# The first normalisation's inverse deviation on ScalarE and VectorE instead of GpSimd

## The diff under test

GpSimd's list loses `rstd` of the first chunk's first normalisation. ScalarE's list begins with a new `deviation_first`, the square root of variance plus epsilon, and VectorE's gets `inverse_first`, the reciprocal of that, ahead of `norm1`. The decay's exponential becomes a piece of its own behind `deviation_first`, and in `constants` the wait for it moves down, to the first operation that uses it.

```diff
@@ GpSimd, start=
-                (rstd, FIRST, 0), (mix_weights_before, 0), (retention_decay,), (rstd, SECOND, 0), (negated_mean, SECOND),
+                (mix_weights_before, 0), (retention_decay,), (rstd, SECOND, 0), (negated_mean, SECOND),
@@ ScalarE
-            act.wait_ge(ld_small, 16)
-            act.activation(wdec[:], cols[:, 0, :], ACT.Exp).then_inc(s_exp_w, 1)
             act.wait_ge(s_ident16, 1)
+
+            def deviation_first():
+
+                act.wait_ge(s_norm[0], norm_at(FIRST, "mean"))
+                act.activation(ve[0][FIRST.p][0:FIRST.n], mv[0][FIRST.p][0:FIRST.n, 1:2], ACT.Sqrt,
+                               bias=eps[0:FIRST.n, 0:1]).then_inc(s_norm[0], 1)
+
+            def decay_weight():
+
+                act.wait_ge(ld_small, 16)
+                act.activation(wdec[:], cols[:, 0, :], ACT.Exp).then_inc(s_exp_w, 1)
@@ ScalarE, start=
-                (evac_first, 0), (evac_first, 1), (scaled_first, 1, 0), ...
+                (deviation_first,), (decay_weight,), (evac_first, 0), (evac_first, 1), (scaled_first, 1, 0), ...
@@ VectorE, constants
-                dve.wait_ge(s_exp_w, 1)
                 dve.tensor_scalar(nfirst[:], cols[:, 1, :], -1.0, None, ALU.mult)
                 dve.tensor_scalar(bgh[:], cols[:, 6, :], 0.5, None, ALU.mult)
+                dve.wait_ge(s_exp_w, 1)
                 dve.tensor_scalar(wdec[:], wdec[:], -1.0, None, ALU.mult).then_inc(s_wdec, 1)
@@ VectorE
+            def inverse_first():
+
+                dve.wait_ge(s_norm[0], norm_at(FIRST, "eps"))
+                dve.reciprocal(rs[0][FIRST.p][0:FIRST.n], ve[0][FIRST.p][0:FIRST.n]).then_inc(s_norm[0], 1)
@@ VectorE, start=
-                (stats1, FIRST), (unmixed,), (norm1, dve, FIRST), (constants,), (mixed_first, 0), (mixed_first, 1),
+                (stats1, FIRST), (unmixed,), (inverse_first,), (norm1, dve, FIRST), (constants,), (mixed_first, 0), (mixed_first, 1),
```

More of the change, by code:

```diff
@@ L816, in _ @@
             run(step, start=[
-                (evac_first, 0), (evac_first, 1), (scaled_first, 1, 0), (scaled_first, 1, 1), (scaled_first, 2, 0),
+                (deviation_first,), (decay_weight,), (evac_first, 0), (evac_first, 1), (scaled_first, 1, 0), (scaled_first, 1, 1), (scaled_first, 2, 0),
                 (scaled_first, 2, 1), (mix_weights_now, 0), (evac_k, FIRST), (norm1_second,),
```

## The program it belongs to

```python
def _layernorm(x, axis=-1, eps=1e-05):
    m = jnp.mean(x, axis=axis, keepdims=True)
    v = jnp.var(x, axis=axis, keepdims=True)
    return (x - m) / jnp.sqrt(v + eps)

xk = x * time_mix_k + xx * (1.0 - time_mix_k)     # xx: x, one step back; the same for xv, xr
k = jnp.einsum('btc,dc->btd', xk, W_key)          # the same for v, r
w = -jnp.exp(time_decay)
wkv = _wkv(w, time_first, k, v)                   # scan over time
...
x = x + _L0_attn_ref(_layernorm(x), ...)          # sublayer 1
x = x + _L0_xattn_ref(_layernorm(x), ctx, ctx, ...)   # sublayer 2: retention and a tanh recurrence over 128 steps
x = x + _L0_ffn_ref(_layernorm(x), ...)           # sublayer 3: quantised feed-forward
```

## The kernel as it stood

| | before |
|---|---|
| time, median of 3 runs (lowest to highest) | 166.53 us (164.85 to 166.54) |
| profiled execution: time, span of its slowest core | 164.78 us, 163.0 us |
| spans of the eight cores | 162.4 to 163.0 us |
| busy: TensorE, VectorE, ScalarE, GpSimd | 93%, 77%, 51%, 36% |
| granted TensorE clock, mean of each core | 0.996 to 1.000 |
| first recurrence matmuls on the chain of waits | from 26.37 us |
| ScalarE's Exp of the decay | 0.20 us, from 3.04 us |

### Its profile

How to read it: one execution, slowest core, us unless ns; L and a number is a source line. 1 busy time by engine, 2 the same in 40 slices (tenths; PEclk the granted TensorE clock), 3 DMA queues, 4 the chain that set the end, 5 groups by cost and what they waited for, 6 DMA issues and landing times.

```text
span 163.0 us, 5728 instructions; the slowest of 8 cores (162.4 to 163.0 us)
## 1 busy us (share of the span) xinstructions
PE 151.0 (93%) x2247; PEld 119.6 (73%) x2247; DVE 125.9 (77%) x532; ACT 83.5 (51%) x301; POOL 58.1 (36%) x143
## 2 busy tenths in 40 slices
PE   0599779999999999999999999999999999999982
PEld 0497366986798988878998997769976676656641
DVE  5779858898886699998987999895765367774692
ACT  3666546667866776746345653324262433133741
POOL 5633673144256477561281863020213100000300
PEclk9999999999999999999999999999999999999999
DMA  3999980000000000000000000000000000000000
GB/s 63 254 324 344 328 313 25 0 6 0 4 6 0 4 0 6 0 4 0 6 4 0 4 0 4 32 4 2 4 0 4 6 32 4 0 6 0 32 0 32
DMA packets 3338, 7.57 MB, mean 46 GB/s; under 512 B 496, under 2 KB 1648, under 8 KB 2928
## 3 DMA queue, kind: packets, MB, share of 16 engines
q1 hardware_dynamic: 3312, 7.22, 14.2%
HBM read 6.69 MB, written 0.52 MB: 44 GB/s over the span
## 4 chain that ended last, share of the span: by engine, by line
PE 79%; DVE 8%; ACT 4%; DMA 3%; issue 2%; POOL 1%; SPq 1%; DVEq 0%; ACTq 0%; POOLq 0%
PE ps_rec L1257 23%; PE ps_rec L1278 16%; PE ps_rec L1283 10%; PE ps_a L1336 9%; PE ps_rec L1426 3%; PE ps_x L1296 3%; DMA xin<-in_x 3%; PE ps_gu L1474 3%; PE ps_x L1302 2%; PE ps_f L1302 2%; PE ps_x L1514 1%; DVE amh L1157 1%; PE ps_rec L1397 1%; DVE rec L1039 1%; PE ps_gu L1483 1%
## 5 line engine op out<-in xcount | busy, mean ns | idle before, releaser
L1257 PE MATMUL ps_rec<-warm 128*128 128x376 f16 (+1 forms) x235 | 64.3, 346 | 0.0
L631 ACT ACTIVATE ps_ring<-ps_rec 128x8 f32<-128x8 f32 x127 | 20.6, 163 | 56.6 <-PE ps_rec L1283 55.9
L1278 PEld LDWEIGHTS ps_rec<-gs_hi,a_hi 128*128 128x128 f16 x508 | 31.7, 96 | 17.6 <-DVE gs_hi L858 14.4
L1278 PE MATMUL ps_rec<-gs_hi,a_hi 128*128 128x4 f16 x508 | 42.8, 169 | 0.2
L1278 PE MATMUL ps_rec<-gs_hi,a_lo 128*128 128x4 f16 x508 | 41.3, 167 | 0.0
L858 DVE SCALAR_TENSOR_TENSOR gs_hi<-tau,ps_ring 128x8 f16<-128x8 f32 x127 | 21.2, 167 | 18.8 <-ACT ps_ring L631 16.7
L1278 PEld LDWEIGHTS ps_rec<-gs_hi,a_lo 128*128 128x128 f16 x508 | 32.8, 97 | 0.0
L1283 PE MATMUL ps_rec<-gs_lo,a_hi 128*128 128x4 f16 x508 | 32.7, 169 | 0.0
L862 DVE TENSOR_TENSOR_SCAN gs_lo<-ps_ring,gs_hi 128x24 f16<-128x24 f32 x127 | 26.3, 207 | 4.3
L1257 PEld LDWEIGHTS ps_rec<-warm 128*128 128x128 f16 x235 | 20.2, 97 | 7.5
L1283 PEld LDWEIGHTS ps_rec<-gs_lo,a_hi 128*128 128x128 f16 x508 | 21.3, 97 | 0.0
(11 more groups left out here) (238 smaller groups left out, 280.0 us busy)
## 6 DMA issues: line engine op xcount, KB each, us to landing
w_in<-in_gate SPq DMA_DIRECT2D x1, 1024.0 KB, 10.2
w_in<-in_up SPq DMA_DIRECT2D x1, 1024.0 KB, 12.6
w_in<-in_down SPq DMA_DIRECT2D x1, 1024.0 KB, 15.8
xin<-in_x SPq DMA_DIRECT2D x4, 128.0 KB, 10.2
cin<-in_ctx SPq DMA_DIRECT2D x1, 512.0 KB, 7.0
out<-ot SPq DMA_DIRECT2D x4, 128.0 KB, 1.8
wk<-in_wk SPq DMA_DIRECT2D x1, 256.0 KB, 3.3
wv<-in_wv SPq DMA_DIRECT2D x1, 256.0 KB, 4.6
```

The costliest lines, as they stand in the source:

```text
L631: act.activation(state, halves(ps_rec[s.p], s)[:, :, k * B:(k + 1) * B], ACT.Tanh, scale=1.0 / PRE_SCALE).then_inc(s_state, 1)
L1257: pe.matmul(spare[:, 0:w], warm[:, 0:P], warm[:, 0:w], start=not add, stop=True, skip_group_check=add)
L1278: pe.matmul(out(m), w[:, k2, m * P:(m + 1) * P], gs_hi[q][:, :, k2, 2], start=False, stop=False, skip_group_check=True)
```

## On the chip

New time over old: 1.0066, so slower.

| | before | after |
|---|---|---|
| time, median of 20 runs (lowest to highest) | 164.97 us (164.70 to 166.54) | 166.12 us (165.97 to 166.32) |
| ratio after / before, 95% interval | | 1.0066 (1.0053 to 1.0078) |
| spans of the eight cores in the profiled execution | 162.4 to 163.0 us | 163.8 to 164.5 us |

The change makes the kernel 0.66% slower, 1.15 us by the medians. Of the three runs of before that were known ahead of the prediction (median 166.53 us) two were unusually high ones; over 20 runs the median is 164.97 us.

A forecast was written before the change was run, and what follows sets the result against it. The prediction took the set-up to be bound by the second chunk's input and normalisation, unedited. VectorE's order eats the 0.43 us gain and slack covers delays, so the path's sum is 0.0 us: 166.4 us, between 164.9 and 166.9.

The forecast's parts named there:

- the sum for ScalarE's list: Set-up ahead of the recurrence: after the root, one table load, then the decay's exponential; 3.68 + 1.28 + 0.20 = 5.16 us.
- the strongest way to a slower kernel: Exponential's table load late or doubled, x_mix slips over 1 us, slack used up: about 167.3 us; over 1% slower: 0.05.
- the slack: Before the first exponential: its difference is ready at 10.48 us, ScalarE held until 11.15; 0.6 us covers some tenths of delay.
- a start of the recurrence set by the second chunk's input: Waits run from that input (about 7.8 us) through statistics, root and normalising into the exponentials at 11.15 us, none edited.
- eat the gain there: VectorE's wdec starts at 5.2, not 4.83, constants end at 6.12; x_mix starts at 6.12 to 6.2, before 6.14.
- the forecast of no change: Whole kernel: sum on the path 0.0 us; within 1% of the time before, chance 0.90.
- The hand-over itself: First chunk's normalisation through small ScalarE (0.20) and VectorE (0.16) operations: xn starts near 3.93 us, 0.43 us earlier.
- such a gain meets the second chunk's path: At the first exponential: a gain coming through would still wait, ScalarE being held by the second chunk's xn until 11.15 us.

## Review

### Why the prediction was wrong

**The main cause.** ScalarE's first table load, 1.28 us, moved from 0.72 us, where it cost nothing, to behind the wait for the first chunk's statistics, so that it stands between mv (the chunk's mean and variance) and the normalised x. The recurrence then began 1.15 us later in the mean of the eight cores (27.33 against 26.18 us), which is the whole loss. With only one wait moved away from the square root, so that this load runs at 0.72 us again, the kernel took 165.18 us and its ratio to the one before was 1.0001 (0.9986 to 1.0016), where the change as made has 1.0066 (1.0053 to 1.0078). Everything else of the change, the second load too, was still in it.

**The step that failed first** was the sum for ScalarE's list: the root right after mv, one load of 1.28 us, then the decay's exponential. It counted the new load only, and left the old one at the start without looking at what orders it. Counted from mv's end, the normalisation of x (xn) was forecast to start after 0.52 us and the exponential to end after 1.75; on the slowest core after the change they came at 1.90 and 3.18 us (mv ended at 3.80, xn started at 5.70, the exponential ended at 6.98). The prediction did name a load taken late or doubled as the strongest way to a slower kernel, though for the exponential's load and not the root's, and priced it at 167.3 us with little weight. The time came to 166.12.

**The second failed step** was the slack: 0.6 us in front of the first of the attention's exponentials (bseg), and a start of the recurrence set by the second chunk's input, not the first chunk's normalisation. Both were read on core 4, one of the two cores with the largest span (163.0 us). There the second chunk's input came 0.23 us late, and GpSimd's negated mean took 0.60 us in place of 0.19, ending together with VectorE's scan of the first chunk (10.01 and 10.02 us): as the trace reads, most of the slack was tied to the first chunk's own work, which a delay moves along. On the other seven cores bseg started within 0.04 us of the first chunk's difference, the input that it needs, and the chain of waits ran from the first chunk's input through its normalisation. The statistics of the second chunk stand behind x_mix in VectorE's list, so that a late x_mix (the mixing of tokens) moved both paths: 1.14 to 1.40 us at x_mix (3.86 to 4.12 us from mv's end, against 2.72) became 1.15 us of time.

**What was right.** The second load stands between the root and the decay's exponential, and VectorE's constants, which need that exponential, eat the gain there: with the first load hidden at the start, the evacuation came 0.2 to 0.3 us earlier than before, counted from mv's end, x_mix between 0.23 us earlier and 0.3 later, and the time did not change beyond its interval. Without the first load's delay the forecast of no change would have held. The hand-over itself was sized fairly: with no load on the path (and the root left out) xn came 0.32 us earlier and x_mix 0.37, where 0.43 was forecast for xn. That such a gain meets the second chunk's path held as well, on six of eight cores: without loads the ratio was 0.9995 (0.9975 to 1.0015). But the late input showed on two of the six only; on three GpSimd was still busy with the retention's decay.

**The second load's share.** With the first load alone (Identity for the root, one load behind the statistics) x_mix came 3.62 to 3.64 us after mv's end, 0.9 us later than before; the second load adds 0.2 to 0.5 us to that. The ratio with the first alone was 1.0036 (1.0015 to 1.0057), and the mean span of the eight cores rose by about 70% of what the whole change adds. The two are not additive: alone, the second load nearly hides in what the hand-over saves (ratio 1.0001).

**The base.** The prediction set out from 166.53 us, the median of three runs; 20 runs give 164.97. The time after, 166.12 us, is near the 166.4 forecast and within its range by this accident only: against the right base the kernel lost 0.66% where no change was forecast.

### What to carry to other kernels

A table load has a place in ScalarE's list as any instruction. Ahead of the first wait it cost nothing here, behind it about 1 us (165.18 against 166.12, by one wait moved). When the first activation changes, look in the compiled list at which side of the wait its load stands. Before slack is taken from a chain of waits, read the same place on the other cores: the slack may exist on that one alone, as it did here on one of eight. And look at what makes the other path late: part of it may be work that the change itself moves.

### What the runs showed of the hardware

The switch of tables from root to exponential took 1.28 us and no more on the slowest core after the change: the second load began 0.03 us after the end of the Sqrt (5.46 to 5.49 us), and the exponential began 0.01 us after the load's end (6.77 to 6.78 us). The Trainium skill, ScalarE: Activation LUTs, section What ACT_TABLE_LOAD costs, gives 1283 ns for the load, which the trace repeats, and a drain of about 1380 ns beside it for every switch. No such drain appears in this trace: by an estimate from that figure, the first evacuation, at 6.89 us, would have come more than a microsecond later.

The place of the load went with the number of waits ahead of the activation behind it. With two, as after the change and with the first load alone, one wait stood in front of the load, which began at 3.5 to 4.0 us on the eight cores; with one, as before and with one wait moved, the load began at 0.72 us. Whether it matters which of two waits comes first was not tried.

GpSimd's negated mean (one value for each of 128 partitions) took 0.18 or 0.19 us where it began outside VectorE's scan of 128x264 elements. In the eleven cases of all traces in which it began within the scan, it ended within 0.02 us of the scan's end, and took up to 0.68 us.
